# Layer norms by halves, fewer useless products and another order on VectorE in a twelve-stage decoder kernel

## The edit

There are three parts. The layer norm's statistics, root and scaling run by halves: in the stacked attentions (`halves=True`) the first half is scaled before the second half's statistics begin, elsewhere the steps of both halves interleave. The useless products ahead of the first scores go from 32 to 20 in the cross stages and from 20 to 6 in the masked stage, whose products now write PSUM bank 5 instead of 7. In the masked stage VectorE takes the values and the products ahead before the mask's copy and the second half's query parts.

```diff
-        LN = dict(pe=["xT0", "xT1"], act=["root", "xnT0", "xnT1"], vec=["stats", "aggr", "rstd", "xn0", "xn1"])
+        LN = dict(pe=["xT0", "xT1"], act=["root0", "root1", "xnT0", "xnT1"],
+                  vec=["stats0", "aggr0", "stats1", "rstd0", "aggr1", "xn0", "rstd1", "xn1"],
+                  first=["stats0", "aggr0", "rstd0", "xn0", "stats1", "aggr1", "rstd1", "xn1"])
...
+            if attention_here:
+                add(0)
+            statistics(0)
+            aggregate(0)
+            if attention_here:
+                add(1)
+            if halves:
+                invert(0)
+                scale_rows(0)
+                statistics(1)
+                aggregate(1)
+            else:
+                statistics(1)
+                invert(0)
+                aggregate(1)
+                scale_rows(0)
+            invert(1)
+            scale_rows(1)
...
-            act.wait_ge(vec_done, V.after("aggr" + again))
-            act.activation(rstd[:], moments[:, :, 1], ACT.Sqrt, bias=ln_eps[:]).then_inc(
-                act_done, A.step("root" + again))
+            for h in range(2):
+                act.wait_ge(vec_done, V.after(f"aggr{h}{again}"))
+                act.activation(half(rstd, h), half(moments, h)[:, :, 1], ACT.Sqrt, bias=ln_eps[:]).then_inc(
+                    act_done, A.step(f"root{h}{again}"))
...
-                    sync.wait_ge(vec_done, V.after("aggr"))
+                    sync.wait_ge(vec_done, V.after("aggr1"))
...
-                        keep_busy(pe, 7, 20)
+                        keep_busy(pe, 5, 6)
                     else:
-                        keep_busy(pe, 1, 32)
+                        keep_busy(pe, 1, 20)
...
-                    ln_vector(vec, residual, normed)
+                    ln_vector(vec, residual, normed, halves=True)
...
-                    query_parts_steps(1)
                     if not early:
-                        vec.tensor_copy(mask16[:], mask).then_inc(vec_done, V.step("mask16"))
                         take_values()
                         take_ahead()
+                        vec.tensor_copy(mask16[:], mask).then_inc(vec_done, V.step("mask16"))
+                    query_parts_steps(1)
```

More of the change, by code:

```diff
@@ L198, in plan @@
                 act = [*(["log0", "log1"] if gem else []), *(["ctx0", "ctx1"] if gem or not turned else []), *act]
-                vec = [*(["lifted0", "lifted1", "unshifted0", "unshifted1"] if gem else []), "added0", "added1", *vec]
+                vec = [*(["lifted0", "lifted1", "unshifted0", "unshifted1"] if gem else []), "added0", *vec[:2], "added1", *vec[2:]]
             P.plan(*pe), A.plan(*act), V.plan(*vec), G.plan(*pool)
@@ L284, in out_vector_gem, with ln_vector @@
                     vec_done, V.step(f"unshifted{h}"))
-        LN = dict(pe=["xT0", "xT1"], act=["root", "xnT0", "xnT1"], vec=["stats", "aggr", "rstd", "xn0", "xn1"])
-        def ln_vector(vec, source, target, again=""):
+        LN = dict(pe=["xT0", "xT1"], act=["root0", "root1", "xnT0", "xnT1"],
+                  vec=["stats0", "aggr0", "stats1", "rstd0", "aggr1", "xn0", "rstd1", "xn1"],
+                  first=["stats0", "aggr0", "rstd0", "xn0", "stats1", "aggr1", "rstd1", "xn1"])
+        def ln_vector(vec, source, target, again="", halves=False):
             vec.wait_ge(loaded["x"], 16)
@@ L294, in ln_vector, with add, statistics, aggregate @@
                 out_vector_gem(vec)
[L295 to L300, removed]
+            def add(h):
+                vec.wait_ge(pe_done, P.after(f"proj{h}"))
+                vec.tensor_tensor(half(residual, h), half(residual, h), by_batch(2 + h), ALU.add).then_inc(
+                    vec_done, V.step(f"added{h}"))
+                vec.wait_ge(vec_done, V.after(f"added{h}"))
+            def statistics(h):
                 for b in range(HB * h, HB * h + HB):
                     last = vec.bn_stats(stats[:, b], source[:, b])
[L303 to L311, removed]
+                last.then_inc(vec_done, V.step(f"stats{h}{again}"))
+            def aggregate(h):
+                vec.wait_ge(vec_done, V.after(f"stats{h}{again}"))
+                for b in range(HB * h, HB * h + HB):
+                    last = vec.bn_aggr(moments[:, b], stats[:, b])
+                last.then_inc(vec_done, V.step(f"aggr{h}{again}"))
+            def invert(h):
+                vec.wait_ge(act_done, A.after(f"root{h}{again}"))
+                vec.reciprocal(half(rstd, h), half(rstd, h)).then_inc(vec_done, V.step(f"rstd{h}{again}"))
+            def scale_rows(h):
+                vec.wait_ge(vec_done, V.after(f"rstd{h}{again}"))
                 for b in range(HB * h, HB * h + HB):
@@ L492, in stacked_attention @@
                       [*LN["act"], "qhigh0", "khigh"]),
-                 vec=([*LN["vec"], *(["wclip", "wrec", "rows0", "rows1", "rows2", "rows3"] if prepare else []),
+                 vec=([*LN["first"], *(["wclip", "wrec", "rows0", "rows1", "rows2", "rows3"] if prepare else []),
                       *(["bias16"] if bias is not None else []), "qrest0", "qmid0", "qlow0", "qhigh1", "qrest1", "qmid1", "qlow1", "clear",
@@ L496, in stacked_attention @@
                          "z", "peak", "less0", "less1"] if prepare else [])] if early else
-                      [*LN["vec"], "qrest0", "qmid0", "qlow0", "krest", "kmid", "qhigh1", "qrest1", "qmid1", "qlow1",
-                       "mask16", *made, "ahead_k", "ahead_v0", "ahead_v1", "clear"]),
+                      [*LN["first"], "qrest0", "qmid0", "qlow0", "krest", "kmid", *made, "ahead_k", "ahead_v0", "ahead_v1",
+                       "mask16", "qhigh1", "qrest1", "qmid1", "qlow1", "clear"]),
                  pool=[*([] if early else ["klow"]), *(["bias"] if ob is not None else []),
@@ L1648, in phase_memory @@
                  act=[*LN["act"], "pv", "keys", "hidden", "branch", "kv", "abs_k", "sin_k", "cos_k", "gates", "l1",
-                      "ahead_k", "ahead_v", "log", "root", "w_pos", "w_kv", "tokens", "root2", "ln"],
+                      "ahead_k", "ahead_v", "log", "root", "w_pos", "w_kv", "tokens", "root02", "root12", "ln"],
                  vec=[*LN["vec"], "const", "carry", "cv", "cm", "sv", "k0", "angle", "sm", "pc", "ps", "p", *ternary_steps("L1"),
@@ L1885, in quantised_ffn @@
                      "hT0", *[x for b in range(1, B) for x in (f"hT{b}", f"o{b - 1}")], f"o{B - 1}"],
-                 act=["root", "xqT0", "xqT1", *act_names],
+                 act=["root0", "root1", "xqT0", "xqT1", *act_names],
                  vec=[*LN["vec"], "amax", "aclip", "inv", "sx", "x0", "xq0", "x1", "xq1", "scales", "scales2", *vec_names,
@@ L2098, in recurrence @@
             home = ahead["L2"]
-            plan(pe=["ahead_k", *LN["pe"], "inputs", "hT"], act=["root", "ahead_k", "xnT0", "xnT1"],
+            plan(pe=["ahead_k", *LN["pe"], "inputs", "hT"], act=["root0", "root1", "ahead_k", "xnT0", "xnT1"],
                  vec=[*LN["vec"], *ternary_steps("L3"), "r"], pool=["ahead_rest"])
@@ L2312, in _ @@
                 def _(pool):
-                    pool.wait_ge(vec_done, V.after("aggr"))
+                    pool.wait_ge(vec_done, V.after("aggr1"))
                     pool.tensor_copy(pick16, W("L2", "pick", rows=slice(0, rows))).then_inc(pool_done, G.step("pick"))
```

## The program it belongs to

```python
def _layernorm(x, axis=-1, eps=1e-05):
    m = jnp.mean(x, axis=axis, keepdims=True)
    v = jnp.var(x, axis=axis, keepdims=True)
    return (x - m) / jnp.sqrt(v + eps)

x = x + _L0_attn_ref(_layernorm(x, axis=-1), ...)             # latent attention
x = x + _L0_xattn_ref(_layernorm(x, axis=-1), ctx_1024, ...)  # cross-attention
x = x + _L0_ffn_ref(_layernorm(x, axis=-1), ...)
x = x + _L1_attn_ref(_layernorm(x, axis=-1), ...)             # phase memory, with a norm of its own
x = x + _L1_xattn_ref(_layernorm(x, axis=-1), ctx_1024, ...)
x = x + _L1_ffn_ref(_layernorm(x, axis=-1), ...)              # ternary weights
x = x + _L2_attn_ref(_layernorm(x, axis=-1), ...)             # recurrence over 128 tokens
x = x + _L2_xattn_ref(_layernorm(x, axis=-1), ctx_1024, ...)
x = x + _L2_ffn_ref(_layernorm(x, axis=-1), ...)              # 8 experts
x = x + _L3_attn_ref(_layernorm(x, axis=-1), ...)             # self-attention under a sparse mask
x = x + _L3_xattn_ref(_layernorm(x, axis=-1), ctx_1024, ...)
x = x + _L3_ffn_ref(_layernorm(x, axis=-1), ...)              # ternary weights, gated
```

## The kernel as it stood

| | before |
|---|---|
| time, median of 3 runs | 794.76 us (794.38 to 796.63) |
| the profiled execution's own time | 795.63 us |
| its span | 793.8 us |
| mean granted clock of TensorE, share of full speed | 0.816 |
| TensorE busy (matmuls) | 573.2 us, 72% |
| VectorE busy | 523.1 us, 66% |
| ScalarE busy | 331.9 us, 42% |
| GpSimd busy | 193.3 us, 24% |
| useless products in it (`keep_busy`, L329) | 308, 75.1 us |

### One profiled run, no edit

How to read it: one execution, slowest core, us unless ns; L and a number is a source line. 1 busy time by engine, 2 the same in 40 slices (tenths; PEclk the granted TensorE clock), 3 DMA queues, 4 the chain that set the end, 5 groups by cost and what they waited for, 6 DMA issues and landing times. The chain is left out here.

```text
span 793.8 us, 14070 instructions
## 1 busy us (share of the span) xinstructions
PE 573.2 (72%) x5585; PEld 314.2 (40%) x5594; DVE 523.1 (66%) x1028; ACT 331.9 (42%) x540; POOL 193.3 (24%) x280
## 2 busy tenths in 40 slices
PE   4899988766483297656655487659996789788664
PEld 2265555443232244423333344443334444434423
DVE  3889968785779458688300056747667767589577
ACT  3145652474566224536222323644332225424535
POOL 1885641211013412010200002100664231111020
PEclk9889989888695578975655577979999999999885
DMA  9500122200001241000400032000000733040000
GB/s 361 221 1 1 41 67 57 55 8 1 0 0 40 66 85 29 7 1 0 107 2 2 2 63 50 8 1 0 1 0 0 166 76 90 15 94 10 3 0 26
DMA packets 34896, 34.93 MB, mean 44 GB/s; under 512 B 16656, under 2 KB 30608, under 8 KB 34192
## 3 DMA queue, kind: packets, MB, share of 16 engines
q1 hardware_dynamic: 29360, 29.06, 13.8%
q10 hardware_dynamic: 5472, 4.98, 3.0%
HBM read 11.56 MB, written 0.52 MB: 15 GB/s over the span
## 5 line engine op out<-in xcount | busy, mean ns | idle before, releaser
L942 DVE TENSOR_REDUCE stack_max<-psum 128x8 f32<-128x1024 f32 x80 | 94.6, 1214 | 30.6 <-PE psum L628 29.4
L784 ACT ACTIVATE probsT<-psum 128x1024 f32<-128x1024 f32 x64 | 65.6, 1025 | 40.6 <-PE psum L664 22.3
L329 PE MATMUL psum<-ident 128*128 128x512 bf16 x308 | 75.1, 403 | 5.7 <-PEq L2101 1.9
L2139 PE MATMUL psum<-scratch,weights_L 128*32 128x8 f32 x1016 | 37.6, 212 | 37.0 <-ACT scratch L2181 37.0
L864 POOL CAST peak_parts<-stack_max 128x16 bf16<-128x16 f32 x40 | 7.9, 198 | 228.7 <-DVE stack_max L942 228.7
L2342 PE MATMUL psum<-normedT_padded,weights_L 128*128 128x512 f32 x128 | 60.9, 618 | 0.1
L2107 DVE TENSOR_TENSOR residual<-residual,psum 128x1024 f32<-128x1024 f32 x1 | 1.2, 1221 | 76.1 <-PE psum L2152 76.1
L329 PEld LDWEIGHTS psum<-ident 128*128 128x128 bf16 x308 | 31.5, 103 | 47.2 <-issue 17.9
L2181 ACT ACTIVATE scratch<-psum 128x8 f32<-128x8 f32 x128 | 22.8, 178 | 57.7 <-PE psum L2139 55.9
L664 PE MATMUL psum<-scratch 64*128 64x128 bf16 x640 | 34.9, 234 | 16.0 <-ACT probsT L784 11.7
L2139 PEld LDWEIGHTS psum<-scratch,weights_L 128*32 128x32 f32 x1016 | 25.5, 140 | 52.6 <-ACT scratch L2181 49.6
(11 more groups left out here) (372 smaller groups left out, 1243.2 us busy)
## 6 DMA issues: line engine op xcount, KB each, us to landing
scratch<-scratch SPq DMA_DIRECT2D x46, 128.0 KB, 4.3
scratch<-scratch ACTq DMA_DIRECT2D x38, 128.0 KB, 4.2
scratch<-scratch SPq DMA_DIRECT2D x18, 256.0 KB, 3.6
weights_L<-in_L SPq DMA_DIRECT2D x1, 3160.0 KB, 19.5
weights_L<-in_L SPq DMA_DIRECT2D x1, 2561.0 KB, 25.1
weights_L<-in_L SPq DMA_DIRECT2D x1, 1958.0 KB, 13.6
weights_L<-in_L SPq DMA_DIRECT2D x1, 1476.0 KB, 6.9
scratch<-ternary_L SPq DMA_DIRECT2D x5, 256.0 KB, 3.5
```

What stands on the lines that cost most here:

```text
L329: pe.matmul(by_batch(n), ident16[:], over_batches(ident16[:], HB), start=True, stop=True)
L784: act.activation(flat(probsT[:, heads]), banks(4, 2) if bias is None else flat(biased_scores[:, heads]), ACT.Exp, scale=scale if bias is N ...
L942: vec.tensor_reduce(out, psum[:, 2 * h:2 * h + 2, :].rearrange("p t (i k) -> p t i k", k=T), AXIS_X, ALU.max).then_inc(half_max, 1)
L2139: last = pe.matmul(banks(2, 2)[32 * j:32 * j + 32, t * B:(t + 1) * B], W("L2", "wh", 32 * j, 32), states[:, t - 1], start=False, stop=True ...
```

## Expected

A chain of small steps, not one engine, was taken to bound each attention stage's head. Masked stage -3.6, cross stages -1, interleaved norms -0.6 sum to -5.2 us; 0.7 taken back gives 790.3 us, range 787.0 to 794.5.

## Timing with the edit

Run time stayed within half a per cent, down by 0.34%.

The changed kernel took 792.72 us (median of 20 runs, 789.09 to 795.88) against 794.97 us for the kernel before (20 runs, 791.93 to 799.96): a ratio of 0.9966, 95% interval 0.9953 to 0.998. Measured once more, beside the kernel before, it took 0.9955 (0.9929 to 0.9981). So it is faster by 0.34 to 0.45%, 2.3 to 4.3 us by the medians. Three executions among all that follow, at 1263.96, 1603.61 and 1615.62 us, are slow ones and are counted in no time or ratio here.

The account below looks back on a forecast made before the run.

Parts of the forecast that it names:

- The masked stage: Head of the masked stage: useless products end earlier, key copies bind, first scores near 634.3 instead of 637.9: -3.6 us.
- 0.7 us set aside for all steps downstream: Whole kernel: 0.7 us taken back from the summed gain of 5.2 us for what downstream steps give up.
- The lead of the first half: Layer norms of the attention stages: second half later by about 0.65 us in the masked stage, 0.4 in cross stages.
- The four cross stages: Head of each cross stage: with fewer useless products the copies bind at once, about -0.3 us each, -1 us together.
- The interleaved norms: Eight other layer norms: root's gap (0.37) goes, a reciprocal (0.20) comes; about -0.1 us each, -0.6 in the sum.
- The way to the other side: Before first scores TensorE idles, its clock falls, five stages start at half speed: about 796.5 us; no chance of its own.

## Looking back

### Why the prediction was right in direction and too large in size

The prediction was 790.3 us, 4.5 us under the 794.76 it started from, with 787.0 to 794.5 as its range; measured were 792.72 us and a ratio of 0.9966, and 0.9955 when the change was measured again. Direction and range held; the gain came out at half of the forecast by the first medians (2.3 us) and near it by the second (4.3 us). That the sum came so close is in part luck, as its terms missed in both directions.

The main cause of the measured outcome is the layer norm, and it works both ways. Scaling the first half ahead of the second half's statistics, as the change does in the five attention stages, is what loses: the changed kernel with only that undone, so that the halves' steps interleave in every norm, ran in a mean of 789.24 us beside 792.79 for the change on the same chip, 0.9907 of the time before instead of 0.9955. The lead thus takes away about half of what the change could give. Interleaving the halves' steps is what gains: norms interleaved in every stage, with nothing else changed, took 0.9956 of the time before, where the norms with that lead, by themselves, took 1.005. The masked stage's new order and the fewer useless products together, without the norms, took only 0.9984 (0.996 to 1.0007). These figures do not add up to the change: norms with the lead slow the kernel by themselves and not inside the change, and what the eight interleaved norms of the change give alone was not measured.

Step by step:

- The masked stage was to give 3.6 us, because the useless products end earlier and the key copies then set the first scores. This step failed. The first scores did come 5.0 us earlier, even more than said: the last of the first half's copies landed 3.2 us after its issue instead of 5.0, while the second half's copies were not yet in flight. But the stage became only 1.07 us shorter, in both traces of the changed kernel. The prediction took the first scores for the end of the chain, with 0.7 us set aside for all steps downstream, and overlooked that the reorder puts the second half's query parts and the mask's copy between the values and the first maximum on VectorE, at the time when GpSimd splits the next stage's keys. The mask's copy took 1.96 us instead of 0.22 and ended 0.08 us after a GpSimd step; the copy of the second half's middle part took 2.14 us, where the first half's took 0.43 and the second half's 1.20 in the kernel before, and ended 0.28 us after another. With those GpSimd steps cut to 16 of 1024 columns, in the changed kernel with all norms interleaved, the two copies took 0.22 and 0.43 us, the first maximum came 3.17 us earlier and the first exponential 2.37; 0.86 us of this came with earlier first scores, and the rest is left for the shorter copies. The Trainium skill says in "SBUF — State Buffer", section "Who interferes with whom", that VectorE's copies and casts can, in modes that use two ports, contend with GpSimd for a shared port pair, and that whichever issues first has it for its whole instruction while the other stands still. The trace agrees: the two copies ended 0.08 and 0.28 us after a GpSimd step of 2.12 us, and are short without it.
- The lead of the first half was to put the second half 0.65 us later in the masked stage and 0.4 us in a cross stage. That was right in the masked stage (0.76 us) and in the second cross stage (0.39); in the third it was 0.23. In the last it was 1.11 us, of which 0.77 had passed before the first addition was done, as the output projection ahead of it ran at the lower clock (3.65 us instead of 2.05). In the first, where the clock differed too, the second half came 0.40 us earlier in one trace of the change and 0.10 later in the other. The weight of the shift was mis-sized: it makes the kernel some 3.6 us slower than interleaving does. The direct part is 1.18 us in the masked stage and 0.11 to 0.84 in the cross stages.
- The four cross stages were to gain 0.3 us each, as the copies bind at once. The copies did bind (TensorE waits 2.08 us for them in the last one), and the first exponentials came 0.83, 0.22 and 0.85 us earlier and, in the last stage, 0.54 later: 1.4 us together against 1 predicted, and 0.7 in a second trace of the change. The lengths of these stages, though, changed by +0.15, -0.24, -1.29 and +1.19 us, and in the second trace by +0.14, -0.52, -0.17 and +1.09: the gain at the scores was not kept to the stages' ends, and the last one lost each time, at a granted clock of 0.89 instead of 0.93.
- The interleaved norms were to give 0.1 us each (eight of them make 0.8, where the sum has 0.6). The term was mis-sized: in the first feed-forward stage the time from the first addition to the last scaled row fell from 6.57 to 6.13 us, and in the masked stage with interleaved norms the second half came back 0.42 us earlier than before. The prediction counted the root's wait against the second reciprocal, and left out that with two independent halves each step starts while the one before it is still ending.
- The way to the other side, a fall of TensorE's clock at the first scores, did not come true as told: in the masked stage the first scores behind fewer useless products ran at full clock (0.61 us a pair). The clock fell later, while TensorE stood 3.58 us waiting for VectorE's maximum, and the next pair took 1.04 us. In the first three cross stages it fell some microseconds behind the first scores, as in the kernel before.

What stays open is how the single shifts add up to the whole: in two traces of the same changed kernel the masked stage agrees to 0.02 us, but the first stage differs by 2.1, and the parts measured singly do not sum to the change.

### What to carry to other kernels

Follow a reordered list to the next instruction that another engine waits for: the masked stage's first scores came 5 us earlier and gave 1, as the maximum behind them had been queued after copies that GpSimd held up. When a dependent chain of short steps exists twice, interleave the two instead of finishing one first, unless a consumer really starts on the first: here TensorE made the query product only after both halves' transposes, so the lead bought nothing. Filler products on TensorE that cover a wait for DMA are worth only the part that outlasts the landing: 12 fewer of them, 2.65 us of work, brought the second cross stage's first scores 0.6 us forward where the norm in front of them ended at the same time as before.

### What the runs showed of the hardware that was not expected

A VectorE copy of 128 elements a partition, 0.22 us by itself, took 1.96 us beside a GpSimd step of 2.12 us, nine times as long, while the two instructions behind it, which read PSUM beside a GpSimd step of 1.04 us, kept their 0.68 and 0.69 us.

TensorE's granted clock has two levels in these traces, 0.5 and 1.0 of full speed (1.2 and 2.4 GHz), and small shifts of the work move its falls: norms by halves with the first half ahead averaged a granted clock of 0.799 over 12 runs against 0.8125 for the kernel before on that chip, and in one trace of each the last 18 us of the last cross stage had 0.50 against 0.83. The Trainium skill describes in "TensorE: Matmul & The Clock Gate", section "What's actually happening", a lower default state that activity releases. The trace agrees: behind a wait of 3.58 us a pair of products took 1.04 us, and 4 us on, in steady work, the same pair took 0.60. Of two kernels with nearly the same mean clock (0.8019 and 0.8007) one was still 3.6 us faster, so the clock's mean does not stand for the time.
